# Ranks in the accumulator banks, block copies on two engines, gathered rows scaled on ScalarE

## What was changed

Four things change. (1) The ranks go into banks 6 and 7 in parts of three, three and two tiles, with one product for the offsets in place of two; the pairs' inner products no longer wait for them, and the accumulator is cleared after the last rank is read. (2) Of the four block copies of a step, DVE makes two and ACT two. (3) ACT scales each gathered tile; DVE adds four scaled tiles at a time. This begins with the sixth late pair. (4) GpSimd issues six gathers per three pairs, not seven, and the low part of one weight group ahead of the block stage.

```diff
+PARTS = ((0, 3), (3, 6), (6, 8))
+BACK_FROM = 5
...
+        B_RANK = [6, 7, 6]
...
-                        more = min(got + 7, ST * TOPK)
+                        more = min(got + 6, ST * TOPK)
...
+            def keep_y(n):          # ACT
...
+                act.wait_ge(yg_done, n + 1)
+                for b in range(2, BLK):
+                    act.wait_ge(placed, m * BLK + b)
+                    act.activation(y_sorted[:, bass.ds(at[b - 2], P)],
+                                   ps[:, B_YG + n % 2 * 2 + b % 2, b // 2 * P:(b // 2 + 1) * P], ACT.Copy
+                                   ).then_inc(placed, 1)
...
             for n in range(SH_GROUPS, ZGROUPS):
-                block_silu(n)
+                if n + 1 < ZGROUPS:
+                    block_silu(n + 1)
+                keep_y(n)
...
+            def scale_back(n):
+
+                q, k = back_at(n)
+                act.wait_ge(yk_loaded[n // GT], 16 * GT)
+                if n == 0:
+                    act.wait_ge(coef_done, ST * TOPK + 1)
+                act.activation(y_back(n, n + 1), y_back(n, n + 1), ACT.Copy, scale=coef_s[:, q, k:k + 1]
+                               ).then_inc(scaled, 1)
...
+                if p >= BACK_FROM:
+                    scale_back(2 * (p - BACK_FROM))
+                    scale_back(2 * (p - BACK_FROM) + 1)
...
-                for b in range(BLK):
+                for b in range(2):  # DVE keep_y
                     dve.wait_ge(placed, m * BLK + b)
...
+            def add_back(s):
+
+                h = s // TOPK
+                dve.wait_ge(scaled, GT * (s + 1))
+                if s % TOPK > 0:
+                    dve.wait_ge(added, s)
+                q = slice(h * GT, (h + 1) * GT)
+                dve.tensor_tensor(acc[:, q, :], y_back(GT * s, GT * (s + 1)).rearrange("p (q h) -> p q h", h=H),
+                                  acc[:, q, :], ALU.add).then_inc(added, 1)
...
-                    at = BODY * (i - DRAIN_TURN - 1) + k - 13
-                    if at >= 0:
+                    at = BODY * (i - DRAIN_TURN - 1) + k - BACK_FROM - 2
+                    if at >= 0 and at % 2 == 0:
                         add_back(back)
-                        add_back(back + 1)
-                        back += 2
...
+            def rank(part):
+
+                if part == 0:
                     pe.wait_ge(off_ready, 1)
+                elif part == 2:
+                    pe.wait_ge(ranks_read, 1)
+                first, end = PARTS[part]
+                for q in range(first, end):
+                    dst = ps[:, B_RANK[part], (q - first) * NE:(q - first + 1) * NE]
+                    pe.matmul(dst, first_r[:, :], off_r[:, :], start=True, stop=False)
+                    for before in range(q):
+                        pe.matmul(dst, ones_r[:, :], mask[:, before, :], start=False, stop=False)
+                    last = pe.matmul(dst, before_r[:, :], mask[:, q, :], start=False, stop=True)
...
-                    (route, 3), (turn_combine, 1), (first_inner, 1), (count, None), (clear_acc, None),
-                    (rank, 2), (rank, 3), (first_inner, 2)):
+                    (route, 3), (turn_combine, 1), (first_inner, 1), (first_inner, 2), (count, None)):
...
+            next_inner(0, 0, False)
+            rank(0)
+            rank(1)
+            rank(2)
+            next_inner(0, 1, False)
+            clear_acc()
             turn(0, False, False)
```

More of the change, by code:

```diff
@@ L85 @@
 SP_ENGINE, POOL_ENGINE = mybir.EngineType.SP, mybir.EngineType.Pool
+ACT_ENGINE = mybir.EngineType.Activation
 STEPS = []
@@ L168, in adaln_layer @@
         first_r = sb("first_r", [P, P], F32R)
-        off_r = sb("off_r", [P, 2, NE], F32R)
+        off_r = sb("off_r", [P, NE], F32R)
         off_i = sb("off_i", [1, NE], I32)
@@ L235, in by_block, with back_at, y_back @@
             return home[:, n * BANK:(n + 1) * BANK].rearrange("p (r b) -> p b r", b=BLK)
-        def y_back(q, k):
-            return arena[:, (q * TOPK + k) * H:(q * TOPK + k + 1) * H]
+        def back_at(n):
+            return n // (TOPK * GT) * GT + n % GT, n // GT % TOPK
+        def y_back(first, end):
+            return arena[:, first * H:end * H]
         comb_dram = nc.dram_tensor("combine_scratch", (EC, CHUNK), F32, kind="Internal").ap()
@@ L279, in adaln_layer @@
         y_stored = sem("y_stored")
-        yk_loaded = [sem(f"yk_loaded{q}") for q in range(ST)]
+        yk_loaded = [sem(f"yk_loaded{s}") for s in range(ST * TOPK // GT)]
         out_stored = sem("out_stored")
@@ L351, in adaln_layer @@
         placed = sem("placed")
+        scaled = sem("scaled")
         added = sem("added")
@@ L382, in expert_bias, with first_columns @@
                     .to_broadcast((end - first, 2, NE)))
-        def first_columns(m):
+        def first_columns(m, first=0, end=BLK):
             full, over = STEPS[m]
             if over is None:
-                return off_i[0:1, full * BLK:(full + 1) * BLK]
-            return tab_i[0:1, 0, over * BLK:(over + 1) * BLK]
+                return off_i[0:1, full * BLK + first:full * BLK + end]
+            return tab_i[0:1, 0, over * BLK + first:over * BLK + end]
         def full_expert(m, b):
@@ L564, in rank_consts @@
                 pool.memset(first_r[0:1, :].bitcast(F32), 1.0).then_inc(slot_set, 1)
+                pool.memset(first_r[HALF:HALF + 1, :].bitcast(F32), 1.0).then_inc(slot_set, 1)
                 pool.tensor_copy(slot_f[:, :], slot_i[:, :]).then_inc(slot_set, 1)
@@ L627, in send @@
                     q, k = n // TOPK, n % TOPK
-                    pool.wait_ge(idx_ready, q // GT + 1)
+                    pool.wait_ge(idx_ready, min(q // 3, 2) + 1)
                     pool.indirect_dma_start(
@@ L635, in fetch @@
                 for n in range(first, end):
-                    q, k = n // TOPK, n % TOPK
+                    q, k = back_at(n)
                     pool.indirect_dma_start(
-                        out=y_back(q, k), out_offset=None,
+                        out=y_back(n, n + 1), out_offset=None,
                         in_=y_rows[:, :], in_offset=bass.IndirectOffsetOnAxis(ap=row_idx[:, q, k:k + 1], axis=0)
-                        ).then_inc(yk_loaded[q], 16)
+                        ).then_inc(yk_loaded[n // GT], 16)
             def second_lo():
@@ L658, in _ @@
                     sent = more
+            weights_lo(WG * (DRAIN_TURN + 1) + 2, 2)
             pool.wait_ge(comb_ready, GC)
@@ L683, in _ @@
                 for s in range(1 if i == TURNS - 1 else BODY // WG):
-                    weights_lo(WG * i + s + 2, (s + 2) % RING)
+                    if (i, s) > (DRAIN_TURN + 1, 0):
+                        weights_lo(WG * i + s + 2, (s + 2) % RING)
                     if (i, s) == (DRAIN_TURN + 1, 0):
@@ L842, in block_silu @@
                 last.then_inc(g_done, 1)
+            def keep_y(n):
+                m = n - SH_GROUPS
+                _, at = nc.values_load_multi_w_load_instructions(
+                    first_columns(m, 2, BLK), engines=(ACT_ENGINE,), min_val=0, max_val=COLS - P,
+                    skip_runtime_bounds_check_because=BOUNDED)
+                act.wait_ge(yg_done, n + 1)
[4 more added lines that the diff above has]
+                                   ).then_inc(placed, 1)
             def keep_turned(n):
@@ L847, in keep_turned @@
                 act.activation(y_out[:, n * BANK:(n + 1) * BANK], ps[:, n % B_YT, :], ACT.Copy).then_inc(yt_kept_a, 1)
+            weights_hi(WG * (DRAIN_TURN + 1) + 2, 2, DRAIN_TURN + 2)
             block_silu(0)
@@ L852, in _ @@
                 keep_x(n)
+            act.wait_ge(off_ready, 2)
+            act.wait_ge(tab_ready, 48)
+            act.wait_ge(yg_kept, SH_GROUPS)
+            act.wait_ge(xt_kept_d, XT_GROUPS // 2)
+            block_silu(SH_GROUPS)
             for n in range(SH_GROUPS, ZGROUPS):
-                block_silu(n)
+                if n + 1 < ZGROUPS:
+                    block_silu(n + 1)
+                keep_y(n)
             for n in range(0, XT_GROUPS, 2):
@@ L858, in _ @@
             silu(BODY * (DRAIN_TURN + 1), 0)
-            with act.Fori(DRAIN_TURN + 1, TURNS - 1) as i:
-                turn(i, False, False)
-            turn(TURNS - 1, True, False)
+            def scale_back(n):
+                q, k = back_at(n)
+                act.wait_ge(yk_loaded[n // GT], 16 * GT)
[3 more added lines that the diff above has]
+                               ).then_inc(scaled, 1)
+            for p in range(PAIRS - BODY * (DRAIN_TURN + 1)):
+                i, k = DRAIN_TURN + 1 + p // BODY, p % BODY
+                j = BODY * i + k
+                if j + 1 < PAIRS:
+                    silu(j + 1, (k + 1) % RING)
+                gated_hi(j, k % RING, k)
+                if k % WG == 1 and WG * (DRAIN_TURN + 1) + 2 < WG * i + k // WG + 2 < WGROUPS:
+                    s = (k // WG + 2) % RING
+                    weights_hi(WG * i + k // WG + 2, s, i + (1 if s == 2 else 2))
```

(84 more changed lines are left out.)

## The program it belongs to

```python
# x: (1, 2048, 128); all float32
h = layernorm(x) * (1 + ca) + sa
x = x + ga * attn(h)                 # a linear recurrence over the 2048 tokens between projections
h = layernorm(x) * (1 + cb) + sb
x = x + gb * ffn(h)

def ffn(x):                          # 2048 tokens, 160 experts, 8 chosen per token, width 64
    probs = sigmoid(x @ router_w.T + expert_bias)
    top_w, top_idx = top_k(probs, 8)
    top_w = top_w / (sum(top_w) + 1e-9) * 2.5
    combine[t, top_idx[t]] = top_w[t]            # zero elsewhere
    h1 = silu(einsum('th,eih->eti', x, w_gate)) * combine.T[:, :, None]
    routed = einsum('eti,ehi->th', h1, w_down)
    return routed + silu(x @ w_gate_shared.T) @ w_down_shared.T
```

## Where the time went without the edit

| Stretch of the span (us) | what runs | PE busy | DVE busy | ACT busy | PE clock | DMA share |
|---|---|---|---|---|---|---|
| 60 to 100 | ranks, first pairs | 36.53 of 40 | 24.74 | 17.66 | 0.77 | 0.67 |
| 100 to 130 | pairs | 30.00 of 30 | 25.41 | 23.63 | 1.00 | 1.03 |
| 262 to 350 | blocks, turning | 74.42 of 88 | 58.21 | 32.35 | 0.96 | 0.49 |
| 365 to 455 | late pairs with gathers | 76.78 of 90 | 73.67 | 56.95 | 1.00 | 1.00 |
| 455 to 470 | last pairs | 13.46 of 15 | 14.71 | 8.11 | 1.00 | 0.33 |
| 470 to 485.1 | what is left after the pairs | 1.38 of 15.1 | 9.70 | 0.69 | 0.65 | 0.17 |

### One profiled run, no edit

How to read it: one execution, slowest core, us unless ns; L and a number is a source line. 1 busy time by engine, 2 the same in 40 slices (tenths; PEclk the granted TensorE clock), 3 DMA queues, 4 the chain that set the end, 5 groups by cost and what they waited for, 6 DMA issues and landing times.

```text
span 485.1 us, 8217 instructions
## 1 busy us (share of the span) xinstructions
PE 407.7 (84%) x2279; PEld 321.5 (66%) x2279; DVE 369.8 (76%) x840; ACT 263.0 (54%) x373; POOL 237.0 (49%) x285
## 2 busy tenths in 40 slices
PE   7777589999999999678988888886999878888870
PEld 5456487888888787456777766775867656666640
DVE  4998835888888998664777677676586678899996
ACT  3157604777778777364433333431587665666540
POOL 2687033887878872115332233100058888887400
PEclk9998857999999999998999999997999999999995
DMA  8000362999999999954544555351999999999612
GB/s 244 22 0 7 104 166 66 277 274 273 280 279 275 266 256 239 310 171 142 157 138 128 138 142 135 103 143 56 348 247 232 234 233 237 236 236 212 178 39 65
DMA packets 46328, 88.35 MB, mean 182 GB/s; under 512 B 17170, under 2 KB 21522, under 8 KB 46292
## 3 DMA queue, kind: packets, MB, share of 16 engines
q1 hardware_dynamic: 40004, 77.43, 59.9%
q0 software_dynamic: 6144, 10.50, 8.8%
q10 hardware_dynamic: 144, 0.00, 0.0%
HBM read 77.79 MB, written 10.10 MB: 181 GB/s over the span
## 4 chain that ended last, share of the span: by engine, by line
PE 34%; DVE 32%; DMA 17%; issue 7%; ACT 4%; DVEq 3%; SPq 2%; POOL 0%
PE ps L1452 13%; DVE arena L1215 13%; DMA xn<-combine_scratch 12%; PE ps L1465 8%; DVE ps L1001 5%; PE ps L1474 4%; DVE g_lo L1007 4%; DVE xn L1264 2%; DMA arena<-combine_scratch 2%; DVE comb L1230 2%; DVEq L1215 2%; PE ps L1617 2%; DMA x_sb<-x 1%; PE ps L1442 1%; DVE arena L965 1%
## 5 line engine op out<-in xcount | busy, mean ns | idle before, releaser
L769 ACT ACTIVATE ps<-ps 128x1024 f32<-128x1024 f32 x80 | 80.7, 1009 | 82.9 <-PE ps L1452 81.2
L1007 DVE TENSOR_TENSOR g_lo<-ps,g_hi 128x1024 fp32r<-128x1024 f32 x81 | 98.4, 1215 | 1.3 <-ACT g_hi L782 1.3
L1215 DVE COPY arena<-ps 128x128 f32 x224 | 65.2, 291 | 37.5 <-DVE arena L1215 16.6
L782 ACT ACTIVATE g_hi<-ps 128x1024 fp32r<-128x1024 f32 x81 | 82.8, 1022 | 9.1 <-DVE ps L1001 9.0
L620 POOL TENSOR_TENSOR w_lo<-w_raw,w_hi 128x384 fp32r<-128x384 f32 x52 | 52.2, 1026 | 69.9 <-ACT w_hi L798 69.2
L840 ACT ACTIVATE g_blk<-ps 64x256 f32<-64x256 f32 x116 | 43.6, 376 | 71.9 <-PE ps L1580 71.1
L629 POOL DMA_INDIRECT dispatched<-xn,row_idx x64 | 62.2, 971 | 39.2 <-DVE row_idx L1065 21.7
L637 POOL DMA_INDIRECT arena<-expert_rows,row_idx x64 | 60.9, 952 | 18.0 <-issue 18.0
L1001 DVE TENSOR_TENSOR ps<-ps,arena 128x1024 f32<-128x1024 f32 x44 | 54.2, 1231 | 19.9 <-ACT ps L769 12.3
L1452 PE MATMUL ps<-h_hi,w_hi 128*128 128x512 f32 x162 | 54.7, 418 | 16.3 <-DVE g_lo L1007 14.5
L1474 PE MATMUL ps<-g_lo,w_hi 128*128 128x512 f32 x162 | 51.0, 396 | 5.4 <-DVE g_lo L1007 5.2
(11 more groups left out here) (215 smaller groups left out, 628.0 us busy)
## 6 DMA issues: line engine op xcount, KB each, us to landing
arena<-combine_scratch SPq DMA_DIRECT2D x88, 256.0 KB
h2T<-combine_scratch SPq DMA_DIRECT2D x48, 256.0 KB
w_raw<-experts SPq DMA_DIRECT2D x27, 384.0 KB
ws<-experts SPq DMA_DIRECT2D x21, 384.0 KB, 3.5
xn<-combine_scratch SPq DMA_DIRECT2D x24, 256.0 KB
expert_rows<-arena SPq DMA_DIRECT2D x16, 256.0 KB, 2.6
xn<-experts SPq DMA_DIRECT2D x6, 384.0 KB, 3.3
arena<-dispatched SPq DMA_DIRECT2D x8, 256.0 KB, 10.9
```

Of the source, the lines that this page charges most:

```text
L769: act.activation(slot(z), slot(z), ACT.Silu).then_inc(silu_done, 1)
L782: act.activation(g_hi[:, k % RING, :].rearrange("p (b n) -> p b n", b=2), slot(z), ACT.Copy).then_inc(hi_ready, 1)
L1007: dve.tensor_tensor(g_lo[:, k % RING, :].rearrange("p (b n) -> p b n", b=2), slot(z), g_hi[:, k % RING, :].bitcast(F32).rearrange("p (b n) ...
L1215: dve.tensor_copy(y_sorted[:, bass.ds(at[b], P)], ps[:, B_YG + n % 2 * 2 + b % 2, b // 2 * P:(b // 2 + 1) * P]).then_inc(placed, 1)
```

## On the chip

Change in run time: -6.3%.

The changed kernel takes 457.22 us (median of ten runs, 454.38 to 459.56) against 489.58 us for the kernel before (median of ten, 483.93 to 493.2). The ratio of the times is 0.9368, with a 95% interval of 0.9325 to 0.9412. Some executions are slower, whatever the kernel: the ratios and the medians of the experiments leave them out, the ratio above leaves out three runs of the kernel before (the other seven have a median of 486.99 us), and no times are read from the two profiles that fell into such an execution, the first of the changed kernel (465.69 us) and that of the kernel with seven gathers (464.1 us).

A forecast was written before the change was run, and what follows sets the result against it. Four stretches, each with its own bound: ranks 7 us, blocks 9 (a DVE copy chain), late pairs 2 (broadcast loads, DMA full), tail 6; 24 us off 490.07 gives 466 us, range 457 to 478.

The forecast's parts named there:

- the four places: Ranks, blocks, late pairs and tail: each stretch has its own bound and the change acts in all; 24 us together.
- Ranks: Before the pairs: inner products move ahead of or between ranks, eight rank products go, later pairs bound by PE; 7 us.
- Block copies: Block stage, 56 steps: four copies stay one chain shared by DVE and ACT, 1.97 us a step to 1.8; 9 us.
- Tail: After the last pair: 18 multiply-adds of 6.68 us give way to one add of about 0.69 us; 6 us.
- Late pairs: Late pairs wait on broadcast loads behind a full DMA; one gather fewer in three pairs eases it; about 2 us.
- the engines have room: Late pairs: with the DMA full, the engines have room; part of the term of about 2 us.
- the way to a slower time: ScalarE as in-order bound: scales waiting for late gathers cost 0.6 us a late pair, 20 us; slower had chance 0.04.

The follow-up runs named there:

- second series: Kernel before and changed kernel timed again beside the experiments, nothing else altered: 484.8 us and 457.48 us, ratio 0.9432 (0.9371 to 0.9494).

## Looking back

### Why the prediction was right

The forecast was 466 us, 457 to 478, about 24 us off the 490.07 us of three runs. Measured are 457.22 us, at the very edge of that range. The direction and the four places held. Part of the distance is the starting point: the seven runs of the kernel before on which the measured ratio rests have a median of 486.99 us, which makes the gain 29.8 us. In a second series it was 27.3 us. Between the trace of the kernel before and that of the changed kernel the four stretches that were forecast give 23.2 us (ranks 6.2, blocks 8.5, late pairs 2.4, tail 6.1), close to the 24 us; another 5.6 us lie in two stretches that were not forecast (see what stays open).

The main cause is three gains of nearly the same size that add up, each shown by putting one part back in the second series: the ranks alone cost 7.8 us, the block copies 10.4 us, and the late pairs with the tail 9.6 us. Their sum, 27.8 us, is close to the 27.3 us of the whole change, so no large help or hindrance between the parts is seen. The intervals of the ratios leave each of these costs open by some 3 to 4 us; in their own stretches of the traces the three cost 6.2, 8.5 and 7.4 us.

**Ranks, 7 us forecast, 7.8 us measured, 6.2 in their stretch of the trace.** The reason given was that ranks in the accumulator banks no longer hold back the third inner product, that eight products fall away, and that the pairs behind are bound by PE. The order did change so: from the first mask of the chosen experts to the first product into the accumulators it took 21.85 us before and 15.64 after. What the forecast left out is the clock. Before, PE waited 1.73 us ahead of the count of the rows per expert and 2.66 us ahead of the ranks; the granted clock fell from 1.00 (2.4 GHz) to 0.50 (1.2 GHz) between the two waits, at 58.1 us, and the ranks ran with a product each 0.21 us. With inner products moved into these places PE waits 0.37 and 1.42 us there, the clock stays at 1.00 and a product takes 0.11. With the ranks put back, 0.50 and 21.85 us return. An estimate from these rows: the 44 products that are left would take 9.2 us at 0.21 us each and take 4.8 us at 0.11, so much of the 6.2 us can be the clock. That 7 us came near without it was in part luck. Which of the moves keeps the clock up was not tried. The Trainium skill, TensorE: Matmul & The Clock Gate, in "What's actually happening", says that the throttled state is the default and that activity releases it; the trace agrees in so far as the ranks ran at 0.50 where PE had waited longer ahead of them, and at 1.00 where it had waited less.

**Block copies, 9 us forecast, 10.4 us measured, 8.5 in the trace.** The four copies stay one chain, and each step was forecast as two DVE copies, two ACT copies and two handovers, 1.76 to 1.8 us against 1.97. The step is 1.79 us: 0.73 + 0.17 + 0.68 + 0.21. The estimate for ACT's two copies (0.73) was 0.05 high and the handovers (0.15 each) a little low. The silus of 0.75 us fit while DVE copies, as was required. With all four copies back on DVE, the stage took 110.17 us, exactly its time before, against 101.65 us.

The Trainium skill, VectorE: DVE Perf Modes, in "The TRN2 errata", has 172 cycles plus the row length at 1.2 GHz for a ScalarE copy out of PSUM; by that an estimate for 128 elements is 0.25 us, and the trace has 0.278 us.

**Tail, 6 us forecast, 6.06 us measured.** The stretch after the last pair went from 15.00 to 8.94 us: 18 multiply-adds became one add. The early start does this, with the order of gathers that allows it, and not the change of engine: with DVE doing the multiply-adds itself but as early, the kernel took 459.66 us against 457.48, its pairs were no longer (130.16 against 130.94 us) and its tail was only 1 us longer.

**Late pairs, 2 us forecast, 2.4 us in the traces (133.37 to 130.94), 1.4 against the kernel with the late pairs and the tail put back (132.37).** The forecast had the engines idle behind a full DMA, so that one gather fewer in three pairs eases the broadcast loads. The 8.13 us that it read from the chain is the length of such a load; DVE itself stood idle for them 15.3 us in all, 2.5 us at most at a time. These waits fell to 6.4 us. They were 9.9 us with six gathers and the multiply-adds on DVE, and 15.1 us with the late pairs put back, so the eased loads are borne out. The step that failed is "the engines have room": ScalarE now stands in the line, waits 10.3 us for gathers before it may scale them, the next pair's silu waits behind the scale, and the chain runs through GpSimd's gathers. This wait had been named as the way to a slower time; it exists and costs little here, as the pairs without it, with the multiply-adds on DVE, took 130.16 us against 130.94. Seven gathers instead of six took 461.22 us against 457.48; the intervals of the two overlap.

**What stays open.** The gain was 29.8 us in the first series and 27.3 us in the second; the intervals of the ratios overlap (0.9325 to 0.9412 and 0.9371 to 0.9494), so no difference is shown. Of the 28.8 us between the two traces, 1.9 us lie ahead of the first mask (56.02 to 54.15) and go with the clock: from 44 to 48 us it was granted at 0.61 and 0.54 in the kernel before and at 1.00 after. It is not the change that does this, for with the change in place but the multiply-adds on DVE it was 0.59 and 0.55 there, and the first mask came at 55.42 us. Another 3.7 us are in the first 45 pairs (148.69 to 144.98), a stretch that varied from 143.78 to 147.90 us between traces of kernels with nearly the same code there; their cause is open.

### What to carry to other kernels

A chain of dependent small copies can be shared by two engines though no two copies overlap: the gain is what the first engine did in between, here the weighing and the gap, less two handovers of 0.2 us. When a short stage of products comes behind a wait, move independent products into the wait: they are done earlier, and here the stage also found the clock at 1.00 instead of 0.50. For a tail of leftovers, ask first whether the work could start earlier in the same loop on the same engine; moving it to an in-order engine makes that engine's main work wait for the data too (here 10.3 us of waits).

### What had not been expected of the hardware

- A rank product started each 0.21 us at a granted clock of 0.50 and each 0.11 us at 1.00. The clock did not fall in the longest wait of PE: in the kernel before it fell at 58.1 us, while PE was at work between a wait of 1.73 us and one of 2.66 us; with the ranks put back it fell 0.6 us into the second wait. With waits of 0.37 and 1.42 us in the same places it did not fall.
- Multiply-adds of 128x128 on DVE that follow one another on the same tile, each waiting for the one before, took 0.37 us each (18 in 6.68 us), on different tiles in turn 0.28 us each (6 in 1.66 us).
- A gather of 128 rows, issued by GpSimd each 1.25 us, could take 8.12 us to land while the DMA was full (a share of 0.99 from 348 to 416 us), about as long as the broadcast load of 8.13 us that held the pairs before.
